# Token loop of an attention and feed-forward kernel: gated parts summed on GpSimd and turned by a DMA transpose, output projection at the round's end

**Trace summary.** How to read it: one execution, slowest core, us unless ns; L and a number is a source line. 1 busy time by engine, 2 the same in 40 slices (tenths; PEclk the granted TensorE clock), 3 DMA queues, 4 the chain that set the end, 5 groups by cost and what they waited for, 6 DMA issues and landing times.

```text
span 1272.6 us, 23369 instructions; the slowest of 8 cores (1258.4 to 1272.6 us)
## 1 busy us (share of the span) xinstructions
PE 1082.5 (85%) x8196; PEld 599.8 (47%) x8196; DVE 682.1 (54%) x1364; ACT 591.4 (46%) x961; POOL 181.0 (14%) x166
## 2 busy tenths in 40 slices
PE   0504868888988989846899999999999999999997
PEld 0302546675666667632344444444444444444443
DVE  3575757776888878763676533423343334323321
ACT  0829537676677777556896612321132112221300
POOL 1088001211121121110000000000000000000011
PEclk9857879999999999977999999999999999999999
DMA  9996487887787787547995521222122221221064
GB/s 207 205 266 184 134 209 217 239 261 189 229 260 223 228 256 231 167 140 256 267 288 174 99 59 41 74 51 75 31 70 50 75 44 49 66 66 34 34 140 109
DMA packets 122451, 190.86 MB, mean 150 GB/s; under 512 B 74080, under 2 KB 76384, under 8 KB 122336
## 3 DMA queue, kind: packets, MB, share of 16 engines
q1 hardware_dynamic: 111216, 162.10, 45.8%
q0 software_dynamic: 11120, 27.27, 8.8%
HBM read 162.07 MB, written 20.97 MB: 144 GB/s over the span
## 4 chain that ended last, share of the span: by engine, by line
PE 68%; DVE 9%; DMA 6%; issue 6%; SPq 5%; ACT 4%; DVEq 1%; POOL 0%; ACTq 0%; PEldq 0%; PEld 0%; POOLq 0%
PE psum L1650 15%; PE psum L1652 15%; PE psum L1667 9%; PE psum L1664 9%; PE psum L303 7%; PE psum L1019 5%; PE psum L311 4%; DMA slab<-wg_l 3%; SPq L403 3%; DMA xq_scr<-xqt 2%; SPq L420 2%; ACT slab L1518 1%; PE psum L901 1%; DMA slab<-wu_l 1%; PE psum L326 1%
## 5 line engine op out<-in xcount | busy, mean ns | idle before, releaser
L1650 PE MATMUL psum<-WG,XQ 128*128 128x512 fp8e4 x1024 | 390.8, 382 | 13.3 <-DVE H L1583 12.9
L1652 PE MATMUL psum<-WU,XQ 128*128 128x512 fp8e4 x1024 | 390.7, 382 | 0.0
L1526 ACT ACTIVATE sg_sb<-psum,gsc 128x512 f32<-128x512 f32 x128 | 87.5, 684 | 373.1 <-PE psum L1650 373.1
L1583 DVE SCALAR_TENSOR_TENSOR H<-psum,usc,sg_sb 128x512 f32<-128x512 f32 x128 | 96.0, 750 | 306.6 <-ACT sg_sb L1526 306.3
L1664 PE MATMUL psum<-WD,xh 128*128 128x512 fp8e4 x512 | 194.0, 379 | 0.0
L1667 PE MATMUL psum<-WD,xh 128*128 128x512 fp8e4 x512 | 194.0, 379 | 0.0
L1650 PEld LDWEIGHTS psum<-WG,XQ 128*128 128x128 bf16 x1024 | 100.7, 98 | 139.6 <-issue 21.5
L1652 PEld LDWEIGHTS psum<-WU,XQ 128*128 128x128 bf16 x1024 | 100.6, 98 | 121.1 <-issue 3.0
L303 PE MATMUL psum<-XN,Wqkv 128*128 128x128 bf16 x2112 | 133.7, 223 | 27.7 <-DVE lsf L1238 22.4
L303 PEld LDWEIGHTS psum<-XN,Wqkv 128*128 128x128 bf16 x2112 | 124.3, 100 | 31.5 <-issue 31.5
L1588 DVE TENSOR_REDUCE hmax<-H 128x1 f32<-128x512 f32 x128 | 87.8, 686 | 13.6 <-DVE H L1583 0.5
(11 more groups left out here) (195 smaller groups left out, 1414.0 us busy)
## 6 DMA issues: line engine op xcount, KB each, us to landing
slabA<-wd_l SPq DMA_DIRECT2D x36, 512.0 KB, 8.7
slabA<-wu_l SPq DMA_DIRECT2D x27, 512.0 KB, 8.3
slab<-wg_l SPq DMA_DIRECT2D x24, 512.0 KB, 7.5
slab<-wu_l SPq DMA_DIRECT2D x24, 512.0 KB, 6.2
slabA<-wg_l SPq DMA_DIRECT2D x21, 512.0 KB, 8.6
slabB<-wd_l SPq DMA_DIRECT2D x19, 512.0 KB, 9.0
xb<-x_own SPq DMA_DIRECT2D x16, 512.0 KB, 28.8
xb<-x_other SPq DMA_DIRECT2D x16, 512.0 KB, 9.3
```

Of the source, the lines that this page charges most:

```text
L1526: e.activation(out=sg_sb[:, i % 2, :], in_=pb[i % 2][:, :], func=AFT.Silu, scale=gsc[:, t:t + 1]).then_inc(silu_ready, 1)
L1583: e.scalar_tensor_tensor(out=hp, in0=pb[2 + i % 2][:, :], scalar=usc[:, t:t + 1], in1=sg_sb[:, i % 2, :], op0=Alu.mult, op1=Alu.mult).then ...
L1650: gi = e.matmul(bg[:, :], XQ[:, t % 4, kk, :], WG[:, nt, kk, :], start=(kk == 0), stop=(kk == 7))
L1652: ui = e.matmul(bu[:, :], XQ[:, t % 4, kk, :], WU[:, nt, kk, :], start=(kk == 0), stop=(kk == 7))
```

**Timings so far.**

| what | us |
|---|---|
| time, median of 3 | 1315.52 (1278.32, 1315.52, 1328.93) |
| profiled execution, its own time | 1274.11 |
| span of its slowest core (3); all cores | 1272.6; 1258.4 to 1272.6 |
| stage 1, until the loop begins | about 160 |
| token loop, until the first feed-forward matmul | about 160 to 583.9 |
| two successive rounds: first score matmul (L874) at | 421.80, 446.17 |
| 232 to 256 us (24.00): busy PE, DVE, ACT, POOL | 21.64, 18.02, 17.24, 4.58 |
| the same stretch: granted TensorE clock, DMA share, GB/s | 1.00, 0.88, 258 |
| GpSimd, each gated part (L1401, L1408), 128x1024 | 1.892 each |
| last round: wait for L1408, until | 10.19, 574.86 |

**Reference program.**

```python
x = L0_attn_x                              # [4, 4096, 1024] f32
xn = _layernorm(x)
def attn(x):                               # x is xn here; B, S, D = x.shape
    q, k, v = jnp.split(x @ qkv_w + qkv_b, 3, axis=-1)
    # 16 heads of 64, causal window of 128 keys, softmax
    local = _local_attention(heads(q), heads(k), heads(v))
    pooled = x.reshape(B, 64, 64, D).mean(axis=2)       # 64 latent tokens
    rq = x @ rq_w + rq_b                                # 4 heads of 64
    rk, rv = jnp.split(pooled @ rkv_w + rkv_b, 2, axis=-1)
    lattn = softmax(rq rk^T / 8, over earlier chunks)
    remote = (lattn rv) @ rout_w + rout_b
    gate = sigmoid(local @ gl_w + remote_h @ gr_w)      # per token and head
    mixed = gate * local + (1.0 - gate) * remote_h
    return mixed @ out_w + out_b
def ffn(x):                                # x is xn here
    gate = silu(bitlinear(x, w_gate)); up = bitlinear(x, w_up)
    return bitlinear(gate * up, w_down)
    # bitlinear: rows of x rounded to 8 bits, weights to -1, 0, 1 times mean|w|
y = x + attn(xn) + ffn(xn)
```

**Change tried.** In the loop, GpSimd sums the two gated parts into msum (its parts are now kept in float32), SyncE issues a DMA transpose of msum into mixT, and the sixteen identity matmuls and the two copies of ScalarE that did this are gone. The output projection stands at the round's end, after the last values, and its two banks are swapped. The remote part is copied out of PSUM by ScalarE, and GpSimd adds its bias in place. VectorE evacuates rq_fm first, with a semaphore of its own, handles the latent scores ahead of the first row maxima, and takes its copies in another order; P has two buffers instead of four. In the functions of the second stage `X` is `pb[7]` and `Y` is `pb[6]`.

```diff
...
     k_c = NEXT("k_c", [128, 8, 128], BF16)
     v_c = NEXT("v_c", [128, NH, 66], BF16)
-    P = NEXT("P", [128, 4, 4, 128], BF16)
+    P = NEXT("P", [128, 2, 4, 128], BF16)
...
     XB1 = cursor[0]
     rem = NEXT("rem", [128, D], F32)
-    m1 = NEXT("m1", [128, D], BF16)
-    m2 = NEXT("m2", [128, D], BF16)
+    m1 = NEXT("m1", [128, D], F32)
...
         e.wait_ge(rq_mm, n + 1)
         last = None
+        if q:
+            e.scalar_tensor_tensor(
+                out=rq_fm[:, :, :],
+                in0=bank[:, 0:256].rearrange("p (a n) -> p a n", a=2),
+                scalar=0.125, in1=rqb[:, :].unsqueeze(2).broadcast_to(
+                    [128, 2, 128]), op0=Alu.mult, op1=Alu.add
+                ).then_inc(rqf_evac, 1)
         if j is not None:
             last = e.tensor_tensor(out=vext[j % 3][:, :, 65],
                                    in0=bank[:, 256:272], in1=bvg[:, :],
...
                                    in1=rbg[:, :], op=Alu.add)
-        if q:
-            last = e.scalar_tensor_tensor(
-                out=rq_fm[:, :, :],
-                in0=bank[:, 0:256].rearrange("p (a n) -> p a n", a=2),
-                scalar=0.125, in1=rqb[:, :].unsqueeze(2).broadcast_to(
-                    [128, 2, 128]), op0=Alu.mult, op1=Alu.add)
         last.then_inc(rq_evac, 1)
@@ -841,7 +844,16 @@
                 e.dma_start(out=piece_buf(p), in_=src
                             ).then_inc(ab_in[p % NSL], 16)
+        def turn_mix(t):
+            e.wait_ge(ms_done, t)
+            if t >= 2:
+                e.wait_ge(o_mm, 2 * t - 2)
+            e.dma_start_transpose(out=mixT[:, :, :],
+                                  in_=msum[:, :]).then_inc(mt_in, 16)
+
         for t in range(NT):
+            if t >= 2:
+                turn_mix(t - 1)
             pieces(t, 0, 4)
             if t >= 2:
...
                         in_=x_own[128 * t:128 * t + 128, :]
                         ).then_inc(xr_in[t % 2], 16)
             pieces(t, 4, 9)
-
+        turn_mix(NT - 1)
         e.wait_ge(rq_evac, NT + 2)
+        e.wait_ge(rem_biased, NT)
         for t in range(4):
             e.dma_start(out=XQ[:, t, :, :].rearrange("p a n -> p (a n)"),
                         in_=xq_scr[t, :, :]).then_inc(xqf_in[t], 16)
-        pieces(NT, 0, 10)
+        pieces(NT, 0, 4)
+        turn_mix(NT)
+        pieces(NT, 4, 10)
@@ -940,28 +957,30 @@
                 else:
                     e.wait_ge(rvo_ready, 1)
                 scores(t, 0)
-                e.wait_ge(rq_evac, t + 2)
+                e.wait_ge(rqf_evac, t + 1)
                 e.wait_ge(v_evac, 2 * t + 4)
-                e.wait_ge(r_evac, 2 * t)
-                e.matmul(pb[6][:, 0:256], identb[:, :],
+                if t >= 2:
+                    e.wait_ge(o_evac, 2 * t - 2)
+                e.matmul(Y[:, 0:256], identb[:, :],
                          latmask_t[:, t, :].unsqueeze(1).broadcast_to(
                              [128, 4, 64]), start=True, stop=False)
                 for oc in range(2):
-                    inst = e.matmul(pb[6][:, 128 * oc:128 * oc + 128],
+                    inst = e.matmul(Y[:, 128 * oc:128 * oc + 128],
                                     rq_fm[:, oc, :], rkz[:, oc, :, :],
                                     start=False, stop=(oc == 1))
                 inst.then_inc(ls_mm, 1)
             if nxt:
-                qk_chunk(e, pb[7], 1024, 0, t + 2).then_inc(k_mm, 1)
...
             if now:
                 e.wait_ge(ex_done, 4 * t + 1)
                 e.wait_ge(pt_evac, 4 * t)
                 p_turn(t, 0)
             if nxt:
                 e.wait_ge(k_evac, 2 * t + 5)
-                qk_chunk(e, pb[7], 0, 0, t + 2).then_inc(q_mm, 1)
+                qk_chunk(e, X, 0, 0, t + 2).then_inc(q_mm, 1)
             if now:
                 e.wait_ge(ex_done, 4 * t + 2)
                 e.wait_ge(pt_evac, 4 * t + 1)
@@ -969,30 +988,9 @@
                 e.wait_ge(a_evac, 4 * t)
                 values(t, 0)
                 scores(t, 1)
-            if prev:
-
-                e.wait_ge(m1_done, t)
-                e.wait_ge(m2_done, t)
-                for half in range(2):
-                    if half == 0 and nxt:
-                        e.wait_ge(k_evac, 2 * t + 6)
-                    elif half == 0 and now:
-                        e.wait_ge(lsub, t + 1)
-                    elif half == 0:
-                        e.wait_ge(r_evac, 2 * t)
-                    elif nxt:
-                        e.wait_ge(q_evac, 2 * t + 3)
-                    else:
-                        e.wait_ge(rq_evac, t + 2)
-                    for c in range(4):
-                        f = slice(512 * half + 128 * c,
-                                  512 * half + 128 * c + 128)
-                        dst = pb[6 + half][:, 128 * c:128 * c + 128]
-                        e.matmul(dst, m1[:, f], identb[:, :],
-                                 start=True, stop=False)
-                        inst = e.matmul(dst, m2[:, f], identb[:, :],
-                                        start=False, stop=True)
-                    inst.then_inc(mt_mm, 1)
+            if nxt:
+                e.wait_ge(k_evac, 2 * t + 6)
+                qk_chunk(e, Y, 0, 1, t + 2).then_inc(q_mm, 1)
             if now:
                 e.wait_ge(pt_evac, 4 * t + 2)
                 e.wait_ge(a_evac, 4 * t + 1)
@@ -1003,40 +1001,17 @@
                 e.transpose(bank[:, 128:256], lpb[:, 128:256],
                             identb[:, :]).then_inc(lt_mm, 1)
             if nxt:
-                if prev:
-                    e.wait_ge(mt_evac, 2 * t - 1)
-                else:
-                    e.wait_ge(k_evac, 2 * t + 6)
-                qk_chunk(e, pb[6], 0, 1, t + 2).then_inc(q_mm, 1)
-            if prev:
-                if t == 1:
-                    e.wait_ge(wout_in, 16)
-                e.wait_ge(mt_evac, 2 * t)
-                for half in range(2):
-                    if half == 1 and nxt:
-                        e.wait_ge(q_evac, 2 * t + 4)
-                    for kk in range(8):
-                        inst = e.matmul(pb[7 - half][:, :], mixT[:, kk, :],
-                                        Wout[:, kk,
-                                             512 * half:512 * half + 512],
-                                        start=(kk == 0), stop=(kk == 7))
-                    inst.then_inc(o_mm, 1)
+                e.wait_ge(q_evac, 2 * t + 3)
+                v_chunk(e, X, 0, t + 2).then_inc(v_mm, 1)
             if now:
                 e.wait_ge(ex_done, 4 * t + 3)
                 e.wait_ge(lt_evac, t + 1)
                 p_turn(t, 2)
-            if nxt:
-                if prev:
-                    e.wait_ge(o_evac, 2 * t - 1)
+                if nxt:
+                    e.wait_ge(q_evac, 2 * t + 4)
                 else:
-                    e.wait_ge(q_evac, 2 * t + 3)
-                v_chunk(e, pb[7], 0, t + 2).then_inc(v_mm, 1)
-            if now:
-                if prev:
-                    e.wait_ge(o_evac, 2 * t)
-                else:
-                    e.wait_ge(q_evac, 2 * t + 4)
-                remote(0)
+                    e.wait_ge(lsub, t + 1)
+                remote(Y, 0)
                 e.wait_ge(ex_done, 4 * t + 4)
                 e.wait_ge(pt_evac, 4 * t + 3)
                 p_turn(t, 3)
@@ -1045,30 +1020,55 @@
                 if nxt:
                     e.wait_ge(v_evac, 2 * t + 5)
...
+                    e.wait_ge(rq_evac, t + 2)
+                remote(X, 1)
             if nxt:
                 e.wait_ge(r_evac, 2 * t + 1)
-                v_chunk(e, pb[6], 1, t + 2).then_inc(v_mm, 1)
+                v_chunk(e, Y, 1, t + 2).then_inc(v_mm, 1)
             if now:
                 e.wait_ge(pt_evac, 4 * t + 4)
                 e.wait_ge(a_evac, 4 * t + 3)
                 values(t, 3)
-                e.wait_ge(r_evac, 2 * t + 2)
+            if prev:
+                if t == 1:
+                    e.wait_ge(wout_in, 16)
+                e.wait_ge(mt_in, 16 * t)
+                for half in range(2):
+                    if half == 0 and now:
+                        e.wait_ge(r_evac, 2 * t + 2)
+                    elif half == 0:
+                        e.wait_ge(rq_evac, t + 2)
+                    elif nxt:
+                        e.wait_ge(v_evac, 2 * t + 6)
+                    elif now:
+                        e.wait_ge(r_evac, 2 * t + 1)
+                    else:
+                        e.wait_ge(o_evac, 2 * t - 2)
+                    for kk in range(8):
+                        inst = e.matmul((X, Y)[half][:, :], mixT[:, kk, :],
+                                        Wout[:, kk,
+                                             512 * half:512 * half + 512],
+                                        start=(kk == 0), stop=(kk == 7))
+                    inst.then_inc(o_mm, 1)
+            if now:
+                if prev:
+                    e.wait_ge(o_evac, 2 * t - 1)
```

(184 more changed lines are left out.)

**Effect.** The edit cost 5.4% of the run time.

The changed kernel took 1351.62 us (median; 1347.61 us at the lowest) against 1282.7 us before. The ratio is 1.0545, with a 95% interval of 1.0513 to 1.0578: it is slower by 5.5%. A few executions of each kernel ran with one die at a lower clock, and the ratio leaves them out. The 1315.52 us of the first table is the median of the first three times of the kernel before; 1282.7 is that of all five.

The account below looks back on a forecast made before the run. TensorE's instruction order and few waits were taken as the bound. A gain of 1.3 us a round gave 20 us over fifteen rounds; with 4 us more in the last round, net 16 to 20 gained: 1295 us, range 1250 to 1320.

Parts of the forecast that it names:

- the DMA transpose has about 6 us before the projection: Each round: parts ready 8 to 9 us in, about 6 us left before the projection, landing in 3.2 us.
- The slower outcome that the prediction described: SyncE held until the store is out (7.9 us), transpose late, loop loses 2 us a round: about 1345 us; chance 0.16.
- TensorE's wait for the latent scores less their maximum (lsf): In the loop: 16.9 us over twelve rounds, 1.4 a round, should vanish.
- the sixteen identity matmuls (0.90 us a round): TensorE's matmuls that sum and turn the parts: 0.90 us a round goes.
- the first two turns of P: First exponentials start about 1 us later, so these two turns should wait, together 1.0 us a round.
- The wait for rq_fm: TensorE's wait of 0.55 us a round: some 0.4 goes, because rq_fm is evacuated first.
- The wait for lpb: TensorE's wait in the loop, forecast to stay.
- for drift elsewhere: In each round: of 1.7 us gained, 1.3 taken, the rest allowed for drift elsewhere.
- The last round: Nothing hides the chain: 2.3 us more for the sum, 4 for the transpose, less 2.5: 4 us more.

**Why the prediction was wrong.**

The prediction was 1295 us in a range of 1250 to 1320; measured were 1351.62 us. It took 16 to 20 us off 1315.52, the median of the first three times of the kernel before. Over five times that median is 1282.7 us, and against it the change cost 5.5%, about 70 us.

**The main cause: the DMA transpose of the summed parts is issued some 7 us too late, in seven of the loop's rounds.** It stands in SyncE's list behind weight pieces, and these wait for slots that VectorE frees only from 14.6 us into the same round. In the round from 409.13 to 442.23 us the sum was ready at 419.26, the transpose was issued at 426.20, and the projection began at 434.21 after a wait of 4.33 us; twelve such waits made 38.1 us. With the transpose alone moved ahead of those pieces, the kernel took 1302.18 us and the ratio fell from 1.0545 to 1.0223: 41 us of the loss by the ratios, 49 by the two times. The fifteen rounds fell from 435.8 to 386.9 us, and nearly all of that in the rounds with the late issue. It is more than the waits, since TensorE also ran slower: of the 48.9 us, 35.4 are idle time and 13.5 busy time (330.5 against 317.0 us, at a mean granted clock of 0.94 against 0.97). After the wait of 4.33 us the projection ran at 0.59, in 5.99 us instead of 3.62.

**The step that failed: "the DMA transpose has about 6 us before the projection".** It took the time from data ready to data needed, set 3.2 us to land against it, and left out when the issuing engine gets to the instruction. The first part was nearly right (ready 10.1 us into the round; 8 to 9 were forecast). The issue came at 17.1 us. The landing was mis-sized too: 7.3 us in the median, where a turn of the same size in the quiet stage took 3.2. In the late rounds it took both to miss the projection, which was due 19.2 to 20.8 us into the round. With the issue in time, even the loaded queue was quick enough in all rounds but one, which waited 1.06 us; no run tried a quicker landing with the late issue.

**The slower outcome that the prediction described: its 1345 us came near by luck.** It was a loss of 30 us added to 1315.52; measured from 1282.7 the loss was 70. That the transpose would queue behind weight pieces was right, but the mechanism it named was another. It had SyncE held at the residual load until the output's store is out. SyncE is held there, in the changed kernel and in the one with the transpose issued early (until 411.5 and 416.6 us), but that is over before the sum is ready at 419.3 and 418.6. The store landed in 3.3 us, not 7.9. The hold that costs is the slot wait of 10.3 us behind it.

**What was right.** TensorE's wait for the latent scores less their maximum (lsf) fell from 22.4 us to 1.9, the sixteen identity matmuls (0.90 us a round) went, and the first two turns of P (TensorE's transposes of the exponentials) wait 0.44 and 0.69 us in most rounds, 1.13 together where 1.0 was forecast. The wait for rq_fm, the latent queries, fell by 0.2 us a round, not by 0.4. The wait for lpb, the normalised latent weights, was forecast to stay and all but went: 7.5 us before, 0.5 after.

**The second step that failed: 0.4 us a round "for drift elsewhere".** It was 2.7 in waits alone: the third and fourth turns of P wait 1.50 and 1.18 us in most rounds, and before they waited for nothing. Instead of gaining 1.3 us a round, the loop loses 1.2 with the transpose issued in time (386.9 us for fifteen rounds against 369.4). Part of that is the clock again: without the identity matmuls TensorE should be busy 12.6 us less (0.90 in each of fourteen rounds), and it is 5.1 less (317.0 against 322.1 us), at a granted clock of 0.97 against 0.98. For the waits, two things are shown. The projection, 3.6 us of matmuls, stood between the row maxima and the third turn and covered them; moved to the end alone in the kernel before, it brought a wait of 0.92 us ahead of that turn, 13.0 us over the fifteen rounds and a ratio of 1.0159. And VectorE's new list puts the copy of q's second half ahead of the third row maximum; with the two maxima put back, and the transpose issued early, the fifteen rounds took 377.9 us and the ratio fell from 1.0223 to 1.0106. By that profile the remaining 14.9 us are 8.5 in the fifteen rounds, 7.4 in the last round, 0.6 ahead of the rounds, and 1.6 less in the feed-forward stage. Why the fourth turn still waits 1.20 us for VectorE's copy of the third was not tried by a run.

**The last round** was forecast 4 us longer and was 10.9 (49.6 against 38.7 us up to the first feed-forward matmul). The wait for the mix is 18.47 us there and was 10.19, with the transpose landing 7.5 us after issue where 4 were taken; TensorE's waits for P add 3.2 us (9.0 against 5.8). With the transposes left out, that stretch still took 41.7 us, 12.4 of them a wait for a converted weight piece, and the feed-forward stage grew from 686.0 to 696.4 us, so the time came no lower than with the transposes issued early (1300.76 and 1302.18 us).

**What to carry to other kernels.**

When a transfer takes the place of work on an engine, its latency is only the last of three terms: data ready, issue, landing. Take the landing from a stretch as loaded as the one it will run in. Read the issuing engine's list in order, and ask of every instruction ahead of the new one what it waits for and when in the round that comes; one line moved in such a list was worth 41 us or more here. Work that looks free to move on the bound engine may be what covers another engine's latency, so count which waits it stood in front of before taking it away.

**What the runs showed of the hardware.**

VectorE's lpb, which reads two operands from SBUF (128x256 float32), took 0.425 us with GpSimd idle and 1.12 us in the median beside GpSimd's sum; it ended 0.28 us after that sum did (418.42 + 1.12 = 419.54 against 419.26). With the sum cut to 64 columns it took 0.426 us. VectorE's instructions that read PSUM kept their lengths beside GpSimd's work (the row maxima 0.69 us). The Trainium skill, in "SBUF — State Buffer", section "SBUF: two separate sides", says that VectorE and GpSimd share a pair of ports that one of them locks for its whole instruction, VectorE among other cases when it has two SBUF inputs and the GpSimd operation reads SBUF; these numbers agree.

A DMA transpose of 128x1024 bf16 landed in 3.0 to 12.0 us (median 6.0) when issued early among 512 KB loads, in 3.1 to 10.6 us (median 7.3) in the changed kernel, and in 3.2 us (median) for the same size in the feed-forward stage. The Trainium skill, in "DMA: Bandwidth & Descriptors", section "SWDGE vs HWDGE vs iDMA", ties the plain transpose to SyncE or ScalarE as issuers. No run here tried ScalarE; GpSimd, which makes the sum, was not a place for it by that rule.
